# Causal mask of the score maxima put into the accumulator by two 64-column matmuls per head

## The chip, the cores and the metric

The kernel runs on one core of a Trainium2 chip. The metric is the device time of one execution in microseconds (us), the median of several runs. Engines are named as in the profile: PE is TensorE (PEld its weight loads), DVE is VectorE, ACT is ScalarE, POOL is GpSimd, SP is SyncE, which here issues most DMA transfers.

## The reference

Two layers work on x of shape (8, 512, 128). Each adds `s * silu(ffn)` to x, where s is an attention over the normalised x. The first attention uses squared scores in chunks, the second is an ordinary causal softmax attention with 16 query heads and 4 key heads of 8 values each; its feed-forward part sends each token to one of 8 experts. The change lies in the second attention:

```python
scores = jnp.einsum('bqhd,bkhd->bhqk', q, k) * scale
causal = jnp.triu(jnp.ones((s, s), dtype=bool), k=1)
scores = jnp.where(causal[None, None], -jnp.inf, scores)
w = jax.nn.softmax(scores, axis=-1)
out = jnp.einsum('bhqk,bkhd->bqhd', w, v).reshape(b, s, E)
```

For the softmax the kernel first finds the largest score of each query among the keys that it may see, then forms the exponentials with that maximum taken away.

## The kernel before

All engines run programs that are written out by hand, step by step. A turn has 40 steps and serves one batch element in the first layer, in `first_step`, and one in the second, in `second_step`; the second layer follows nine turns behind. The engines meet through semaphores only, and each takes its instructions in the written order.

**The maxima.** In the turn in which the second layer weighs batch t, PE also makes the maxima of batch t+1. Queries come in four blocks of 128 (i = 0 to 3), and block i needs 128(i+1) keys. A bank of PSUM holds the scores of 4, 2, 1 and 1 heads for i = 0, 1, 2, 3 (`HEADS_IN`), so that a batch needs 4 + 8 + 16 + 16 = 44 banks (`MAX_BANKS`), and three banks are in use in turn. Banks alternate between heads whose queries lie in partitions 0 to 47 and heads whose queries lie in partitions 64 to 111. `max_scores` fills a bank (lines 1015 to 1039): two matmuls at L1031 write the mask of the last 128 keys, -1e30 where a key lies behind its query, with an identity `ident_b` (64 of its rows for each half of the queries) as weights and `mask` as the moving operand; then one matmul for each head at L1035 adds the scores to it. DVE takes the maxima of each bank at L1662, PE transposes them at L1044 (event "m"), ACT and DVE turn them into two bf16 parts (L1277, L1670), and SP writes these as two more rows of the stacked queries (L738).

**What stands around it.** A pair of steps on PE is, in this order: the scores for the exponentials of one step (L1057), one bank of maxima, the same again for the next step, then `weigh` (L1076, the weights times the values) and the events of the step: projections of a later batch (L1003, L1005, L1011), the transposes L847 and L1085, and the expert tiles (L1110, L1117, L1125). ACT forms the exponentials at L1285, POOL zeroes the diagonal block's masked weights at L2007.

**What SP does in a turn.** It issues 24 copies at L730 that stack the parts of the projected queries and keys of a later batch, eight at L738, and for each expert tile a load of 578 KB at L746 (`fetch_weights`, a register load at L745 ahead of it), which L1117 on PE waits for. They stand in one queue in the written order.

**The constants.** POOL makes `mask` and `ident_b` once, in `second_masks` (from L1914) in step 1 of turn 0: two fills, then eight selects of 64 partitions. Behind them on POOL stand the selects of the first layer (L1866), which PE waits for at L838. PE waits for `masks_done` ahead of the first bank of maxima, DVE ahead of one small operation in turn 1.

Of the kernel before, what the change touches and what calls it, by code (L numbers as in the profile page):

```python
# [11 lines left out]
BF16 = mybir.dt.bfloat16  # L12
I32 = mybir.dt.int32

P = 128
# [34 lines left out]
BIG = -1e30  # L50
# [245 lines left out]
def wait_for(eng, count, b, k):  # L296

    eng.wait_ge(count.sem, count.after(b, k))
# [24 lines left out]
def program(nc, aps, out):  # L323
    with ExitStack() as ctx:
        sb = lambda name, shape, dt=F32: ctx.enter_context(nc.sbuf_tensor(name, shape, dt))
# [6 lines left out]
        rows = nc.dram_tensor("rows", (B * T, D), F32, kind="Internal").ap()  # L332
# [30 lines left out]
        w_kv = sb("w_kv", [D, 3 * KH * HD])  # L363
        gate_T = sb("gate_T", [D, E])
        b1_T = sb("b1_T", [P, E, EC])
        mask = sb("mask", [P, 2, P], BF16)
        ident_b = sb("ident_b", [P, 2, P], BF16)
        minus_half = sb("minus_half", [P, B * NB])
        number = sb("number", [P, TILES])
# [122 lines left out]
        masks_done = sem("masks_done")  # L492
# [308 lines left out]
        def _(pe):  # L801
# [213 lines left out]
            def max_scores(b, n):  # L1015

                i, h0 = MAX_BANKS[n]
                heads, keys = HEADS_IN[i], P * (i + 1)
                if n == 0:
                    wait_for(pe, stack_in, b, STACK2_IN - 1)  # L1020
                    if b == 0:
                        pe.wait_ge(masks_done, 10)
                if MB * b + n >= MR:
                    wait_for(pe, max_done, b, n - MR)
                else:
                    wait_for(pe, squares_done, B - 1, STEPS - RING + n)
                bank = mr[:, (MB * b + n) % MR, 0:heads * keys].rearrange("p (h k) -> p h k", h=heads)

                row = 64 * (h0 // GH)
                for half in range(2):  # L1030
                    pe.matmul(bank[:, :, keys - P:keys], ident_b[row:row + 64, half],  # L1031
                              mask[row:row + 64, half, None, :].to_broadcast([64, heads, P]),
                              start=(half == 0), stop=False, skip_group_check=True)
                for h in range(heads):
                    last = pe.matmul(bank[:, h, :],  # L1035
                                     q_stack[b % SBUFS][row:row + HALF_ROWS, (h0 + h) % GH, P * i:P * i + P],
                                     k_stack[b % SBUFS][row:row + HALF_ROWS, (h0 + h) % GH // KH, 0:keys],
                                     start=False, stop=True, skip_group_check=True)
                last.then_inc(max_made.sem, 1)
# [299 lines left out]
        def _(dve):  # L1339
# [247 lines left out]
            def first_step(t, step):  # L1587
# [23 lines left out]
                if batch(t) and step == DOWN_AT + 3:  # L1611
                    gate_f(t)
                if t == 1 and step == 4:
                    dve.wait_ge(masks_done, 12)
                    nc.vector.tensor_scalar(eighths[:], number[:, 0:E], 1.0 / E, None, ALU.mult).then_inc(eighths_done, 1)
                if t == 1 and step in SMALL_AT:
                    small_weights(SMALL_AT.index(step))
# [210 lines left out]
            for turn in ALL_TURNS:  # L1828
                for t1, t2, step in steps_of_turn(turn):
                    if t1 is not None:  # L1830
                        first_step(t1, step)
                    if t2 is not None:
                        second_step(t2, step)

        @block.gpsimd
        def _(pool):
            g = nc.gpsimd
# [74 lines left out]
                                     token[:, n:n + 1], None).then_inc(listed, 16)  # L1912

            def second_masks():  # L1914
                g.memset(mask[:], 0.0).then_inc(masks_done, 1)
                g.memset(ident_b[:], 0.0).then_inc(masks_done, 1)
                for tile_row in range(2):
                    rows = slice(64 * tile_row, 64 * tile_row + 64)
                    pool.wait_ge(masks_done, 2 + 4 * tile_row)
                    for half in range(2):  # L1920
                        g.affine_select(out=mask[rows, half], in_=mask[rows, half], compare_op=ALU.is_ge, fill=BIG,
                                        base=64 * half, pattern=[[-1, P]], channel_multiplier=1).then_inc(masks_done, 1)
                        g.affine_select(out=ident_b[rows, half], in_=ident_b[rows, half], compare_op=ALU.not_equal,
                                        fill=1.0, base=64 * half, pattern=[[-1, P]], channel_multiplier=1)\
                            .then_inc(masks_done, 1)
                pool.wait_ge(masks_done, 10)
                g.iota(number[:], [[1, TILES]], base=0, channel_multiplier=0, allow_small_or_imprecise_dtypes=True)\
                    .then_inc(masks_done, 1)
                g.iota(token[:], [[P, B * NB]], base=0, channel_multiplier=1).then_inc(masks_done, 1)
# [123 lines left out]
            def second_step(t, step):  # L2053
# [21 lines left out]
                for k in tiles_at(t, step, SEND):  # L2075
# [5 lines left out]
                            pattern=[[-1, P]], channel_multiplier=1).then_inc(ident_done, 1)  # L2081
# [43 lines left out]
```

## Time and profile before

| what | us |
|---|---|
| median of three runs | 855.62 |
| lowest and highest of the three | 853.86, 859.32 |
| the profiled execution | 854.77 |
| its span, first to last instruction | 853.0 |

The maxima run from 391 to 796 us of the span; the first 48 us of that stretch still hold the end of the first layer, the expert tiles begin at about 495 us. The profile says for each engine when it was busy, what each instruction waited for, and which chain of instructions ended last. TensorE's granted clock is given in tenths or as a share of full speed: 1.00 is 2.4 GHz, 0.5 is 1.2 GHz.

### The profile page before, as it was taken

The page shows a single profiled execution, that of the slowest core. Times are in us where ns is not written, and L with a number is a line of the kernel's source. Part 1 is how long each engine was busy: PE and PEld are TensorE (multiplying, and loading weights), DVE is VectorE, ACT ScalarE, POOL GpSimd, SP SyncE. Part 2 cuts the span into 40 slices and gives each one's busy share as a digit, 9 for nine tenths or more (in the row PEclk, how much of TensorE's full clock was granted, in tenths as well). Part 3 has the DMA queues.
Part 4 walks back from the last instruction along what each step waited for, and adds up shares of the span by engine and source line. Part 5 has one row for each costly group of instructions (what it writes and reads, how often), then busy time and mean ns, then how long its engine had stood idle before and what let it go on. Part 6 is the DMA issues. An engine that isn't in the chain of part 4 may idle for free.

```text
span 853.0 us, 16241 instructions
## 1 busy us (share of the span) xinstructions
PE 756.1 (89%) x5562; PEld 384.2 (45%) x5562; DVE 556.9 (65%) x1372; ACT 457.1 (54%) x919; POOL 484.8 (57%) x711
## 2 busy tenths in 40 slices
PE   3689899899999999889789799999999999899985
PEld 1224344444444444434344255555655556555511
DVE  4334646445454545446888688878888888778664
ACT  1456656566666576562034565555465565556682
POOL 4544637365656656573753755758566584354452
PEclk9699999999999999999758799999999999999965
DMA  2996747375766666621913233241432424312051
GB/s 80 125 148 70 91 66 77 68 89 75 90 83 75 87 75 88 75 47 41 235 29 46 92 54 123 91 131 71 117 125 94 126 74 116 131 69 108 25 149 49
DMA packets 73490, 76.83 MB, mean 90 GB/s; under 512 B 10473, under 2 KB 66146, under 8 KB 73408
## 3 DMA queue, kind: packets, MB, share of 16 engines
q1 hardware_dynamic: 68896, 70.75, 43.8%
q0 software_dynamic: 3552, 4.24, 1.9%
q10 hardware_dynamic: 960, 0.79, 0.8%
q8 instruction: 45, 0.74, 0.5%
q14 instruction: 37, 0.30, 0.2%
HBM read 13.37 MB, written 6.92 MB: 24 GB/s over the span
## 4 chain that ended last, share of the span: by engine, by line
PE 37%; DVE 8%; issue 4%; ACT 4%; POOL 3%; SPq 3%; DMA 2%; POOLq 0%; ACTq 0%; DVEq 0%
PE ring_mr_pv L1076 7%; PE av_er L1057 5%; PE ring_mr_pv L1035 4%; DVE ffn_stack L1662 4%; PE misc L1117 3%; PE misc L1125 3%; PE ring_mr_pv L1031 3%; ACT q_stack_probs L1285 2%; SPq L730 2%; PE misc L1003 2%; DMA token_list<-token,pos 1%; PE av_er L838 1%; PE misc L1085 1%; DVE prep_project L1653 1%; POOL q_stack_probs L2007 1%
## 5 line engine op out<-in xcount | busy, mean ns | idle before, releaser
L1174 ACT ACTIVATE squares_experts<-ring_mr_pv 128x512 f32<-128x512 f32 x320 | 183.1, 603 | 141.7 <-PE ring_mr_pv L822 135.6
L1285 ACT ACTIVATE q_stack_probs<-av_er 128x512 f32<-128x512 f32 x320 | 175.2, 596 | 140.0 <-PE av_er L1057 138.2
L1662 DVE TENSOR_REDUCE ffn_stack<-ring_mr_pv 128x1 f32<-128x512 f32 (+3 forms) x352 | 206.3, 633 | 18.3 <-PE ring_mr_pv L1035 15.4
L1866 POOL TENSOR_SCALAR_AFFINE_SELECT squares_experts<-squares_experts 128x640 f32<-128x640 f32 (+2 forms) x192 | 86.9, 482 | 125.5 <-ACT squares_experts L1174 125.3
L2007 POOL TENSOR_SCALAR_AFFINE_SELECT q_stack_probs<-q_stack_probs 128x512 f32<-128x512 f32 x128 | 82.4, 664 | 95.5 <-ACT q_stack_probs L1285 94.9
L822 PE MATMUL ring_mr_pv<-q_stack_probs,k_stack_tiles 96*128 96x512 bf16 (+3 forms) x512 | 112.1, 310 | 4.8 <-DMA q_stack_probs<-parts_rows 4.8
L1031 PE MATMUL ring_mr_pv<-mask,ident_b 64*128 64x128 bf16 (+2 forms) x704 | 109.8, 256 | 7.3 <-DVE ffn_stack L1662 6.8
L838 PE MATMUL av_er<-squares_experts,v_ones_stack 128*32 128x512 f32 (+3 forms) x1024 | 96.1, 448 | 6.8 <-POOL squares_experts L1866 6.8
L822 PEld LDWEIGHTS ring_mr_pv<-q_stack_probs,k_stack_tiles 96*128 96x128 bf16 x512 | 46.2, 103 | 80.0 <-issue 42.7
L879 PE MATMUL misc<-xnT_tanh,ffn_stack 128*128 128x512 f32 x96 | 53.9, 644 | 1.5 <-DVE ffn_stack L1380 0.7
L2049 POOL DMA_INDIRECT expert_out<-sg_tile_out,gate_route x39 | 41.7, 1070 | 23.0 <-DVE sg_tile_out L1717 16.0
L1362 DVE TENSOR_TENSOR prep_project<-misc,parts_rows 128x512 f32<-128x512 f32 x32 | 22.1, 691 | 48.9 <-ACT parts_rows L1188 48.9
L1031 PEld LDWEIGHTS ring_mr_pv<-mask,ident_b 64*128 64x128 bf16 x704 | 41.3, 96 | 24.6 <-DVE ffn_stack L1662 14.8
L1057 PE MATMUL av_er<-prep_project 50*128 50x512 bf16 x120 | 47.2, 416 | 4.6 <-DVE ffn_stack L1662 2.5
L1057 PE MATMUL av_er<-ffn_stack 50*128 50x512 bf16 x120 | 42.9, 415 | 6.8 <-ACT q_stack_probs L1285 5.8
L1117 PE MATMUL misc<-squares_experts,k_stack_tiles 128*128 128x128 f32 x312 | 44.3, 285 | 4.0 <-DVE ffn_stack L1670 2.1
L1117 PEld LDWEIGHTS misc<-squares_experts,k_stack_tiles 128*128 128x128 f32 x312 | 38.0, 191 | 20.1 <-issue 15.7
L1035 PE MATMUL ring_mr_pv<-ffn_stack 48*128 48x256 bf16 (+3 forms) x192 | 46.1, 326 | 0.0
L2038 POOL DMA_INDIRECT squares_experts<-rows,gate_route x39 | 40.9, 1048 | 7.5 <-issue 7.5
L1403 DVE COPY av_sb<-av_er 128x512 f32<-128x512 f32 x32 | 21.9, 686 | 35.1 <-PE av_er L838 35.1
L1125 PE MATMUL misc<-k_stack_tiles 128*128 128x128 f32 x312 | 42.2, 278 | 2.3 <-DVE ffn_stack L1670 2.3
L1035 PE MATMUL ring_mr_pv<-prep_project 48*128 48x256 bf16 (+3 forms) x192 | 44.1, 324 | 0.0
(219 smaller groups left out, 1398.6 us busy)
## 6 DMA issues: line engine op xcount, KB each, us to landing
k_stack_tiles<-squares_experts SPq DMA_DIRECT2D x39, 578.0 KB
q_stack_probs<-parts_rows SPq DMA_DIRECT2D x90, 128.0 KB
k_stack_tiles<-parts_rows SPq DMA_DIRECT2D x90, 128.0 KB
prep_project<-prep_project SPq DMA_DIRECT2D x36, 64.0 KB
ffn_stack<-prep_project SPq DMA_DIRECT2D x36, 64.0 KB
x_all<-L_attn_hidden_states SPq DMA_DIRECT2D x8, 256.0 KB, 8.4
rows<-sg_tile_out SPq DMA_DIRECT2D x8, 256.0 KB, 2.3
squares_experts<-L_ffn_W SPq DMA_DIRECT2D x1, 2048.0 KB
```

What stands on the lines that cost most here:

```text
L822: last = pe.matmul(ring[:, n % RING, col:col + w], k_stack1[0:PARTS * FD, h, P * j:P * j + P], q_stack1[0:PARTS * FD, h, P * j:T], start=T ...
L838: last = pe.matmul(av[32 * hh:32 * hh + 32, c % 2, P * j:T], v_ones1[:, j, 4 * c + hh, :], squares[:, c % 2, slot, col:col + T - P * j], s ...
L1031: pe.matmul(bank[:, :, keys - P:keys], ident_b[row:row + 64, half], mask[row:row + 64, half, None, :].to_broadcast([64, heads, P]), start= ...
L1035: last = pe.matmul(bank[:, h, :], q_stack[b % SBUFS][row:row + HALF_ROWS, (h0 + h) % GH, P * i:P * i + P], k_stack[b % SBUFS][row:row + HA ...
L1057: pe.matmul(er[:, n % ER].rearrange("p (h q) -> p h q", h=KH), k_stack[b % SBUFS][rows, g % 2, P * j:P * j + P], q_stack[b % SBUFS][rows, ...
L1117: last = pe.matmul(bank[:, P * c:P * c + P], w_tile[:, k % TRING, P * c:P * c + P], tileT[:], start=(c == 0), stop=True, skip_group_check= ...
L1125: last = pe.matmul(bank[:, 0:D], hid[:, c], w_tile[:, k % TRING, FE + D * c:FE + D * c + D], start=(c == 0), stop=(c == EC - 1))
L1174: nc.scalar.activation(squares[:, c % 2, slot], ring[:, n % RING], ACT.Square)\
L1285: nc.scalar.activation(probs[:, u % 2, group_at(n)].rearrange("p h q -> p (h q)"), er[:, n % ER], ACT.Exp, scale=EXP_SCALE).then_inc(exp_d ...
L1662: nc.vector.tensor_reduce(maxima[:, i, h0:h0 + heads], mr[:, (MB * b + n) % MR, 0:heads * keys].rearrange("p (h k) -> p h k", h=heads), AX ...
L1866: g.affine_select(out=view, in_=view, compare_op=ALU.is_ge, fill=0.0, base=0, pattern=pattern, channel_multiplier=-1).then_inc(masked1.sem, 1)
L2007: g.affine_select(out=view, in_=view, compare_op=ALU.is_ge, fill=0.0, base=0, pattern=[[0, KH], [1, P]], channel_multiplier=-1).then_inc(m ...
```

## The change

`mask` shrinks from 128 to 64 key columns for each half. The first of the two mask matmuls writes only the first 64 of the last 128 keys, with the mask of the first 64 queries; the second writes only the last 64 keys. Since all of the first 64 queries must be masked there, the last row of the second mask (partition 63 of each half) becomes -1e30 throughout, and in the second identity that row has ones for the first 64 queries and zeros for the others: the last query sees all its keys and needs no row. The number of matmuls on PE stays, and so do its waits, but for the count of `masks_done` that it waits for once. POOL makes the new rows by six more selects.

```diff
-        mask = sb("mask", [P, 2, P], BF16)
+        mask = sb("mask", [P, 2, P // 2], BF16)
...
-                        pe.wait_ge(masks_done, 10)
+                        pe.wait_ge(masks_done, 16)
...
                 for half in range(2):
-                    pe.matmul(bank[:, :, keys - P:keys], ident_b[row:row + 64, half],
-                              mask[row:row + 64, half, None, :].to_broadcast([64, heads, P]),
+                    begin = keys - P + 64 * half
+                    pe.matmul(bank[:, :, begin:begin + 64], ident_b[row:row + 64, half],
+                              mask[row:row + 64, half, None, :].to_broadcast([64, heads, 64]),
                               start=(half == 0), stop=False, skip_group_check=True)
...
-                    dve.wait_ge(masks_done, 12)
+                    dve.wait_ge(masks_done, 18)
...
                         g.affine_select(out=mask[rows, half], in_=mask[rows, half], compare_op=ALU.is_ge, fill=BIG,
-                                        base=64 * half, pattern=[[-1, P]], channel_multiplier=1).then_inc(masks_done, 1)
+                                        base=0, pattern=[[-1, 64]], channel_multiplier=1).then_inc(masks_done, 1)
...
-                pool.wait_ge(masks_done, 10)
+                for tile_row in range(2):
+                    rows = slice(64 * tile_row, 64 * tile_row + 64)
+                    pool.wait_ge(masks_done, 10 + 3 * tile_row)
+                    for view, fill in ((mask[rows, 1], BIG), (ident_b[rows, 1, 0:64], 1.0), (ident_b[rows, 1, 64:P], 0.0)):
+                        g.affine_select(out=view, in_=view, compare_op=ALU.is_ge, fill=fill, base=62,
+                                        pattern=[[0, 64]], channel_multiplier=-1).then_inc(masks_done, 1)
+                pool.wait_ge(masks_done, 16)
```

On PE this is a place in the first batch's maxima, where banks of two heads give way to banks of one head; the sizes are queries by heads by keys of what a matmul writes, before:

```order
L1005 MATMUL misc<-xn2T_all,w_kv 64x512
L949 MATMUL misc<-onehot,before 128x32
L951 MATMUL misc<-cum,ones 128x32
L1031 MATMUL ring_mr_pv<-mask,ident_b 128x2x128 x2
L1035 MATMUL ring_mr_pv<-prep_project 128x256 x2
L1031 MATMUL ring_mr_pv<-mask,ident_b 128x128 x2
L1035 MATMUL ring_mr_pv<-prep_project 128x384
```

and now, where the two lines of `max_scores` have become L1032 and L1036:

```order
L1005 MATMUL misc<-xn2T_all,w_kv 64x512
L949 MATMUL misc<-onehot,before 128x32
L951 MATMUL misc<-cum,ones 128x32
L1032 MATMUL ring_mr_pv<-mask,ident_b 128x2x64 x2
L1036 MATMUL ring_mr_pv<-prep_project 128x256 x2
L1032 MATMUL ring_mr_pv<-mask,ident_b 128x64 x2
L1036 MATMUL ring_mr_pv<-prep_project 128x384
```

Nothing has changed its place; each of the 704 mask matmuls writes half as many columns, and the weights that are loaded for it are as wide as before.

On POOL this is the end of `second_masks` with the first-layer selects behind it, before:

```order
L1921 AFFINE_SELECT mask<-mask 64x128
L1923 AFFINE_SELECT ident_b<-ident_b 64x128
L1927 IOTA number 128x39
L1929 IOTA token 128x32
L1866 AFFINE_SELECT squares_experts<-squares_experts 128x5x128
```

and now:

```order
L1926 AFFINE_SELECT mask<-mask 64x64
L1928 AFFINE_SELECT ident_b<-ident_b 64x128
L1935 AFFINE_SELECT mask<-mask 64x64
L1935 AFFINE_SELECT ident_b<-ident_b 64x64 x2
L1935 AFFINE_SELECT mask<-mask 64x64
L1935 AFFINE_SELECT ident_b<-ident_b 64x64 x2
L1938 IOTA number 128x39
L1940 IOTA token 128x32
L1867 AFFINE_SELECT squares_experts<-squares_experts 128x5x128
```

Six selects stand ahead of the two small fills and of the first layer's select.

## Rows read from the trace of the kernel before

**Rows 1.** The page's busy line, and the whole chain's shares by line.

```profile
PE 756.1 (89%) x5562; PEld 384.2 (45%) x5562; DVE 556.9 (65%) x1372; ACT 457.1 (54%) x919; POOL 484.8 (57%) x711
...
by line: PE ring_mr_pv L1076 7.0%; PE av_er L1057 5.1%; PE ring_mr_pv L1035 4.0%; issue 3.8%; DVE ffn_stack L1662 3.6%; PE misc L1117 3.5%; PE misc L1125 3.2%; PE ring_mr_pv L1031 2.8%; ACT q_stack_probs L1285 2.2%; SPq L730 1.9%; PE misc L
```

**Rows 2.** Windows: us, busy us of PE PEld DVE ACT POOL, PEclk, DMA share, GB/s.

```profile
391.00:440.00 49.00, 40.65 (x252) 20.09 (x249) 43.16 (x101) 5.72 (x14) 26.56 (x37) 0.74 0.56 126
440.00:490.00 50.00, 44.29 (x299) 18.09 (x297) 38.26 (x89) 24.59 (x48) 30.10 (x41) 0.74 0.26 60
490.00:800.00 310.00, 294.14 (x2550) 173.10 (x2546) 260.02 (x498) 171.81 (x361) 183.34 (x210) 1.00 0.31 100
```

**Rows 3.** Groups by form: mask matmuls, weights' rows*columns, moving shape, busy us, mean ns.

```profile
L1031 PE MATMUL ring_mr_pv<-mask,ident_b 64*128 64x128 bf16 x512 | 68.2, 228 | 7.1 <-DVE ffn_stack L1662 6.8
...
L1031 PE MATMUL ring_mr_pv<-mask,ident_b 64*128 64x256 bf16 x128 | 22.9, 290 | 0.2
...
L1031 PE MATMUL ring_mr_pv<-mask,ident_b 64*128 64x512 bf16 x64 | 19.6, 410 | 0.0
```

**Rows 4.** Timeline of PE (start, us), one pair of one-head banks.

```profile
621.74 0.39 PE L1057 MATMUL av_er<-prep_project 50*128 50x512 bf16 x1
621.74 0.28 PE L1031 MATMUL ring_mr_pv<-mask,ident_b 64*128 64x128 bf16 x2
621.86 0.32 PE L1035 MATMUL ring_mr_pv<-ffn_stack 48*128 48x384 bf16 x1
621.96 0.27 PE L1031 MATMUL ring_mr_pv<-mask,ident_b 64*128 64x128 bf16 x2
622.03 0.38 PE L1057 MATMUL av_er<-prep_project 50*128 50x512 bf16 x1
```

**Rows 5.** Timeline of PEld: two weight loads for mask matmuls, then one.

```profile
391.29 0.11 PEld L1031 LDWEIGHTS ring_mr_pv<-mask,ident_b 64*128 64x128 bf16 x2 [0.21 <-issue]
391.52 0.09 PEld L1035 LDWEIGHTS ring_mr_pv<-prep_project 48*128 48x128 bf16 x1
```

**Rows 6.** Chain, shares by line: 391:440, 440:490, 490:540, 540:590, 590:640, 690:740, 740:800.

```profile
by line: DVE ffn_stack L1662 17.2%; PE ring_mr_pv L1031 13.6%; PE ring_mr_pv L1035 12.0%; PE misc L1003 8.4%; DVE sg_tile_out L1447 7.7%; PE av_er L838 5.7%; PE misc L847 5.5%; DVE prep_project L1653 4.6%; issue 4.0%; PE misc L940 3.7%; PE 
by line: DMA token_list<-token,pos 24.2%; PE ring_mr_pv L1076 15.3%; PE av_er L1057 9.9%; PE ring_mr_pv L1035 8.8%; POOL q_stack_probs L2007 8.5%; PE ring_mr_pv L1031 8.5%; POOL token_list L1911 6.1%; issue 5.3%; ACT q_stack_probs L1285 4.6
by line: PE ring_mr_pv L1076 16.8%; PE av_er L1057 12.0%; PE misc L1117 10.2%; PE ring_mr_pv L1035 9.3%; PE misc L1125 7.7%; PE ring_mr_pv L1031 6.4%; DVE ffn_stack L1662 5.3%; issue 5.2%; PE misc L1003 4.2%; PE misc L1085 3.3%; ACT q_stack
by line: PE ring_mr_pv L1076 13.0%; PE av_er L1057 10.1%; PE misc L1125 9.9%; PE ring_mr_pv L1035 8.6%; DVE ffn_stack L1662 8.5%; PE misc L1117 8.3%; issue 6.0%; PE ring_mr_pv L1031 5.9%; PE misc L1003 4.3%; ACT q_stack_probs L1285 4.0%; DV
by line: PE ring_mr_pv L1076 15.9%; PE misc L1117 12.7%; PE av_er L1057 9.4%; issue 9.4%; PE ring_mr_pv L1035 7.9%; PE misc L1125 7.7%; PE ring_mr_pv L1031 5.3%; DVE ffn_stack L1662 4.3%; PE misc L1003 4.2%; PE misc L1085 3.2%; PE misc L109
by line: SPq L730 32.0%; PE misc L1117 8.8%; PE misc L1125 7.1%; PE ring_mr_pv L1076 7.1%; SPq L738 6.7%; DMA k_stack_tiles<-squares_experts 6.4%; SPq L745 5.9%; issue 5.7%; PE ring_mr_pv L1035 5.4%; PE av_er L1057 4.9%; SPq L746 2.5%; PE r
by line: PE ring_mr_pv L1076 18.3%; PE av_er L1057 12.8%; PE misc L1117 12.1%; PE misc L1125 10.8%; PE ring_mr_pv L1035 9.4%; DVE ffn_stack L1662 7.2%; ACT q_stack_probs L1285 6.5%; issue 5.6%; PE ring_mr_pv L1031 4.2%; PE misc L1085 2.9%; 
```

**Rows 7.** SP issues two tile loads; PE uses one; a load on the chain.

```profile
621.75 1.83 SPq L746 DMA_DIRECT2D k_stack_tiles<-squares_experts  x2
...
625.24 1.16 PE L1117 MATMUL misc<-squares_experts,k_stack_tiles 128*128 128x128 f32 x8
...
727.46 3.19 DMA k_stack_tiles<-squares_experts
```

**Rows 8.** Timeline of POOL around the masks, and PE's wait behind it.

```profile
33.54 0.28 POOL L1921 TENSOR_SCALAR_AFFINE_SELECT mask<-mask 64x128 bf16<-64x128 bf16 x1 [0.15 <-POOL ident_b L1916]
33.79 0.28 POOL L1923 TENSOR_SCALAR_AFFINE_SELECT ident_b<-ident_b 64x128 bf16<-64x128 bf16 x1
...
35.96 0.16 POOL L1929 IOTA token<- 128x32 int32 x1
37.30 1.36 POOL L1866 TENSOR_SCALAR_AFFINE_SELECT squares_experts<-squares_experts 128x640 f32<-128x640 f32 x3 [1.18 <-ACT squares_experts L1174]
...
45.15 1.07 PE L838 MATMUL av_er<-squares_experts,v_ones_stack 128*32 128x512 f32 x8 [2.67 <-POOL squares_experts L1866]
```

## The prediction

> **What bounds the kernel now.** I read the page's busy line first, then the chain of work that ended last, then the stretches in which the maxima are made, and last single places in the timelines. PE is busy 89% of the span and the next engine 65% [rows 1]. Busy time of pipelined matmuls overlaps, so the chain decides: over the whole span the mask matmuls L1031 hold 2.8% of it, 23.9 of 853.0 us [rows 1]. That is all that the change can shorten; their busy time (68.2 + 22.9 + 19.6 = 110.7 us, [rows 3]) is no measure of it.
>
> The stretch of the maxima has three parts [rows 2]. From 391 to 440 DVE is busy 43.2 of 49 us and TensorE was granted 0.74 of its clock, a mixture of 1.2 and 2.4 GHz. From 440 to 490 the clock is 0.74 too, and 24.2% of the chain is one landing of the token list [rows 6]. From 490 to 800 the clock is 1.00 throughout, PE is busy 294 and DVE 260 of 310 us: PE leads and DVE is close behind.
>
> **What one mask matmul costs.** In a pair of one-head banks [rows 4] the first mask matmul starts at 621.74 and the scores behind the two of them at 621.86, so each takes 0.06 us of the PE's time. The scores for the exponentials start at 621.74 as well: heads in the lower and in the upper partitions run side by side, and a pair of banks pays its mask once, not twice. At 2.4 GHz 128 columns are 128 / 2.4 = 53 ns, so nearly all of the 0.06 is columns. The three forms agree: 228, 290 and 410 ns for 128, 256 and 512 columns [rows 3] are 0.48 and 0.47 ns for each column more, the same for the form of two heads, which writes two separate pieces, as for the one in one piece. So the shorter pieces of the new form should cost nothing extra.
>
> With 64 columns a mask matmul is bounded from below by half, 0.03 us (27 ns of columns and what is fixed), and from above by the old 0.06, if the load of its weights, which stays 128 columns wide, held it up. Two such loads take 0.11 us together where one takes 0.09 [rows 5], so the second begins some 0.02 us behind the first. I take 0.033, which is near the lower end, because 0.02 lies below it: 45% of the mask's time goes. A loss is excluded, since no instruction is added on PE and none is longer.
>
> Of weight loads the Trainium skill ("TensorE: Matmul & The Clock Gate", section "Back-to-back issue gap") says that in a stream of load and matmul pairs matmuls of 128 columns come about 81 ns apart, since the load limits them. The 0.06 us here [rows 4] is shorter than that, so at 128 columns the trace does not bear it out; by that rule the one-head banks would gain nothing, and the sum would be that of the first rival.
>
> **The sum, stretch by stretch.** Mask time on the chain is share times length [rows 6], 45% of it goes, and then I take off what another engine would keep.
> - 391 to 440: 13.6% of 49 = 6.7 us, 3.0 us less. DVE's idle time here is only 49 - 43.2 = 5.8 us, and DVE's lines hold at least 29.5% of the chain (17.2 + 7.7 + 4.6). I take 1.8.
> - 440 to 490: 8.5% of 50 = 4.3, 1.9 less. Most of it lies ahead of the landing of the token list, which is shifted with it; I take 1.5.
> - 490 to 540: 6.4% = 3.2, 1.4 less; I take 1.2. 540 to 590: 5.9% = 3.0, 1.3 less; I take 1.0, since DVE's L1662 holds 8.5% of that chain.
> - 590 to 740, three turns: here SP limits the gain. In the turn of 590 SP issues two tile loads from 621.75 on, a load takes 3.19 us on the chain, so it lands at 624.94, and PE uses it at 625.24 [rows 7]: 0.3 us to spare. SP's queue of copies ahead of it does not shorten when PE does, so what PE gains earlier in the turn ends in a wait at L1117. Between 690 and 740 SP already leads, with 32.0% for L730 alone. I take 0.7 for the first of the three (5.3% of 50 = 2.7, 1.2 less, the 0.3 and then the later part of the turn), 0.5 for the second and 0.4 for the third.
> - 740 to 800, with no more copies of a later batch: 4.2% of 60 = 2.5, 1.1 less; I take 0.9.
>
> Together 1.8 + 1.5 + 1.2 + 1.0 + 0.7 + 0.5 + 0.4 + 0.9 = 8.0 us.
>
> **What it adds.** The six selects on POOL start 0.25 us apart, as those of 64 x 128 do [rows 8]: 1.5 us, and two more waits of POOL on itself at 0.15 us, 0.3. The first-layer select at 37.30 waited 1.18 us for ACT, so 0.6 us of the 1.8 comes out behind it, some 0.1 less for the smaller fill. POOL then works with hardly a pause until PE, which waits 2.67 us for it at 45.15. The bounds are nothing (all in the idle time) and 0.9 us; I take 0.5. PE and DVE wait for the higher counts of `masks_done` long after POOL has reached them, so these waits cost nothing; queued behind POOL's longer piece are its selects and splits of the first layer, and that is the 0.5.
>
> Net 7.5 us. The profiled execution took 854.77 us (1.8 outside its span), so 847.3 against it; the median of the runs, 855.62, lies 0.85 higher, and 848.1 is my forecast for the median, 0.9% faster. A measurement of this kernel tells about 1%, here 8.6 us, from no change: faster begins below 847.1 and slower above 864.2.
>
> **Rivals.**
> - Weight loads hold the short matmuls. Then only banks of four and two heads gain. A batch has 4, 8 and 32 banks with 512, 256 and 128 mask columns a matmul: 2048, 2048 and 4096 columns, so half of the 8.0 is left, 4.0 - 0.5 = 3.5: 852.1. For it: the load is unchanged. Against it: the 0.02 us between two loads [rows 5].
> - DVE and SP take over wherever the clock is full. Then the first two stretches and the last remain, 1.8 + 1.5 + 0.9 - 0.5 = 3.7: 851.9. For it: 260 of 310 us of DVE [rows 2], and SP's 32.0%. Against it: from 490 to 590 PE's lines still lead the chain by far [rows 6].
> - The whole chain shortens: half of 23.9 is 11.9, less 0.5: 844.2. It needs the copies on SP to have room and DVE never to lead.
> - Slower, by the clock. If PE, with less to do in a turn, paused enough that TensorE were granted 1.2 GHz where it now has 2.4, every piece of PE on the chain there would double. PE's lines that can be read hold 70% of the chain from 490 to 540 [rows 6], so half a turn, 25 us, at the lower level costs 17.5 us: 848.1 + 17.5 = 865.6. It makes the kernel slower by 1% from (7.5 + 8.6) / 0.70 = 23 us at 1.2 GHz on. For it: where PE waits for DVE, from 391 to 490, the clock is 0.74 [rows 2]. Against it: from 490 on it has been 1.00 for 310 us with PE busy 95%, and the change takes some 1.7 us out of a turn of 50 (8192 mask columns fewer in a batch, two halves side by side, at 2.4 GHz).
>
> The Trainium skill (same page, "What's actually happening") calls the lower clock the default, which activity lifts. The rows of 391 to 490 agree in that PE waits there and has 0.74; whether 1.7 us of a turn matter no run here shows yet.
>
> **How the numbers follow.** The forecast, a gain of 6 to 10 us, gets 0.52; it lies across the 1% line and I split it 0.20 faster and 0.32 same. The whole chain gets 0.16, all faster. The weight loads get 0.12 and DVE with SP 0.12, both same. The clock gets 0.08, of which 0.06 is slower and 0.02, for a shorter spell of it, same. So faster 0.36, same 0.58, slower 0.06. The range takes in the whole chain at 844.2 and both small gains at 852; its ends, 843.8 and 853.6, leave room for the spread of a median and leave the clock out.
>
> **What would show it.** L1032 with 64 columns starts some 0.03 us apart and its share of the chain falls from 2.8% to about 1.5%. The turns of 490 and 540 shorten by about 1 us, those of 590 to 740 by about half of that, with new waits of L1117 on the tile load. L838 near 45 us starts 0.5 us later. PEclk stays 1.00 from 490 to 800. The forecast is wrong if the mask matmuls still start 0.06 apart, if the three SP turns gain as much as the others, or if the clock falls in a stretch where it was full.

## The result, and the profile after

The changed kernel takes 847.75 us, median of 10 runs (844.33 to 855.71); the kernel before, run beside it, 857.79 (852.16 to 859.35). The ratio is 0.9898, with an interval of 0.9873 to 0.9923: some 8.7 us or 1.0% faster. The forecast of 848.1 us lies 0.35 us from the median. That it comes so close is in part luck: the forecast started from a median of 855.62 us, and its gain of 7.5 us taken from the 857.79 of here would give 850.3. Besides, two of its terms missed by over 3 us in opposite directions, as the table below shows.

The busy line of the page of after, and the page's shares of the whole chain by line, against [rows 1]:

```profile
PE 738.6 (87%) x5562; PEld 373.2 (44%) x5562; DVE 558.2 (66%) x1372; ACT 455.0 (54%) x919; POOL 485.0 (57%) x717
...
by line: SPq L730 5.6%; PE ring_mr_pv L1077 5.6%; issue 4.8%; DVE ffn_stack L1663 3.2%; PE misc L1126 2.9%; PE misc L1118 2.9%; PE ring_mr_pv L1036 2.9%; PE av_er L1058 2.8%; POOL q_stack_probs L2018 2.1%; ACT q_stack_probs L1286 1.8%; SPq 
```

The mask, L1032 now, is no longer among the first ten (the forecast had 1.5% for it, the tenth has 1.8%), and SP's copies L730 have gone from 1.9% to 5.6%, the first place. The whole chain runs through SP's queue for 10% of the span now, where it was 3%, so a line's share of it no longer measures that line's work alone. The mask matmuls by form in after, against [rows 3]:

```profile
L1032 PE MATMUL ring_mr_pv<-mask,ident_b 64*128 64x64 bf16 x512 | 57.8, 198 | 7.9 <-DVE ffn_stack L1663 7.7
L1032 PE MATMUL ring_mr_pv<-mask,ident_b 64*128 64x128 bf16 x128 | 17.4, 230 | 0.5
L1032 PE MATMUL ring_mr_pv<-mask,ident_b 64*128 64x256 bf16 x64 | 12.3, 290 | 0.8 <-DVE ffn_stack L1663 0.8
```

The forms of 128 and 256 columns cost what the same columns cost before (228 and 290 ns), so two pieces of 64 are no dearer than one of 128. The timeline of PE in after (start and length in us) shows the pair of one-head banks that stood in [rows 4]:

```profile
616.77 0.39 PE L1058 MATMUL av_er<-prep_project 50*128 50x512 bf16 x1
616.77 0.23 PE L1032 MATMUL ring_mr_pv<-mask,ident_b 64*128 64x64 bf16 x2
616.84 0.33 PE L1036 MATMUL ring_mr_pv<-ffn_stack 48*128 48x384 bf16 x1
617.00 0.19 PE L1032 MATMUL ring_mr_pv<-mask,ident_b 64*128 64x64 bf16 x1
617.01 0.38 PE L1058 MATMUL av_er<-prep_project 50*128 50x512 bf16 x1
```

The scores start 0.07 us behind the first of the two mask matmuls, where it was 0.12: 0.035 each, the forecast said 0.033. The second L1058 starts 0.24 us behind the first instead of 0.29, so the pair is 0.05 us shorter, the mask time of one bank and not of two. The windows of after, against [rows 2]:

```profile
391.00:440.00 49.00, 39.17 (x250) 18.92 (x242) 44.02 (x101) 7.27 (x16) 25.83 (x35) 0.71 0.54 126
440.00:490.00 50.00, 41.26 (x293) 16.26 (x292) 35.99 (x83) 23.11 (x46) 29.57 (x41) 0.74 0.26 60
490.00:800.00 310.00, 287.35 (x2559) 166.05 (x2558) 261.03 (x500) 173.45 (x368) 185.88 (x213) 0.99 0.31 100
```

The last clock reads 0.99 where it was 1.00: in this profile there is a stretch at 1.2 GHz, 3.4 us from 725.3 on, that was not there.

To compare turns, the table takes the start of each batch's first matmul of L1058 (L1057 before) from the trace; a turn runs from one batch's to the next one's. "First max" is the start of the first L1663 (L1662), and "end" the last instruction. Three profiles of each kernel are given, the second and third from the experiments.

| stretch, us | before | before, 2nd | before, 3rd | after | after, 2nd | after, 3rd | mean change | forecast |
|---|---|---|---|---|---|---|---|---|
| start to first max | 392.99 | 390.70 | 394.29 | 389.39 | 390.01 | 388.77 | -3.3 | +0.5 |
| to the first exponentials | 46.23 | 46.18 | 47.04 | 45.20 | 45.22 | 45.22 | -1.3 | -1.8 |
| turn of 440 | 50.95 | 47.87 | 51.06 | 53.78 | 50.08 | 51.53 | +1.8 | -1.5 |
| turn of 490 | 49.34 | 49.34 | 49.34 | 47.97 | 47.98 | 47.97 | -1.4 | -1.2 |
| turn of 540 | 53.36 | 53.36 | 53.36 | 51.96 | 51.96 | 51.96 | -1.4 | -1.0 |
| turn of 590 | 51.37 | 51.37 | 51.38 | 51.32 | 51.42 | 51.09 | -0.1 | -0.7 |
| turn of 640 | 54.76 | 54.77 | 54.77 | 54.22 | 54.23 | 54.25 | -0.5 | -0.5 |
| turn of 690 | 50.75 | 50.88 | 50.85 | 51.90 | 51.86 | 50.21 | +0.5 | -0.4 |
| turn of 740 | 49.47 | 49.47 | 49.47 | 48.02 | 48.03 | 48.02 | -1.4 | -0.9 |
| rest to the end | 53.82 | 53.70 | 53.49 | 52.53 | 52.76 | 53.50 | -0.7 | none |

Three things are to be explained: the first stretch, in which no mask matmul stands ahead of its last microseconds, holds 3.3 of the 7.8 us; the turn of 590 gains next to nothing and that of 690 loses; the turn of 440 wanders.

### The profile page after: what moved, and what is told of

The parts are those of the page before. It is cut to its first block, busy times and chain, and to the rows that moved or that the text cites. A ratio compares the mean times of both kernels' runs of the same rounds, so it can differ in the third digit from the quotient of the medians.

```text
span 846.3 us, 16251 instructions
## 1 busy us (share of the span) xinstructions
PE 738.6 (87%) x5562; PEld 373.2 (44%) x5562; DVE 558.2 (66%) x1372; ACT 455.0 (54%) x919; POOL 485.0 (57%) x717
## 3 DMA queue, kind: packets, MB, share of 16 engines
q0 software_dynamic: 3552, 4.24, 2.0%
## 4 chain that ended last, share of the span: by engine, by line
PE 27%; SPq 10%; DVE 7%; POOL 7%; issue 5%; ACT 3%; DMA 3%; POOLq 0%; DVEq 0%; ACTq 0%
SPq L730 6%; PE ring_mr_pv L1077 6%; DVE ffn_stack L1663 3%; PE misc L1126 3%; PE misc L1118 3%; PE ring_mr_pv L1036 3%; PE av_er L1058 3%; POOL q_stack_probs L2018 2%; ACT q_stack_probs L1286 2%; SPq L632 2%; DMA token_list<-token,pos 1%; PE av_er L838 1%; SPq L738 1%; PE misc L1003 1%; PE misc L1086 1%
## 5 line engine op out<-in xcount | busy, mean ns | idle before, releaser
L1663 DVE TENSOR_REDUCE ffn_stack<-ring_mr_pv 128x1 f32<-128x512 f32 (+3 forms) x352 | 205.6, 631 | 11.3 <-PE ring_mr_pv L1036 8.9
L822 PE MATMUL ring_mr_pv<-q_stack_probs,k_stack_tiles 96*128 96x512 bf16 (+3 forms) x512 | 109.8, 305 | 4.5 <-DVE prep_project L1363 4.5
L838 PE MATMUL av_er<-squares_experts,v_ones_stack 128*32 128x512 f32 (+3 forms) x1024 | 97.3, 452 | 7.9 <-POOL squares_experts L1867 7.9
L1032 PE MATMUL ring_mr_pv<-mask,ident_b 64*128 64x64 bf16 (+2 forms) x704 | 87.1, 212 | 9.2 <-DVE ffn_stack L1663 8.5
L1032 PEld LDWEIGHTS ring_mr_pv<-mask,ident_b 64*128 64x128 bf16 x704 | 39.8, 96 | 32.8 <-DVE ffn_stack L1663 20.6
L1118 PE MATMUL misc<-squares_experts,k_stack_tiles 128*128 128x128 f32 x312 | 45.2, 289 | 5.2 <-DMA k_stack_tiles<-squares_experts 3.0
L1058 PE MATMUL av_er<-prep_project 50*128 50x512 bf16 x120 | 45.8, 421 | 3.7 <-ACT q_stack_probs L1286 1.7
L1118 PEld LDWEIGHTS misc<-squares_experts,k_stack_tiles 128*128 128x128 f32 x312 | 38.8, 195 | 21.2 <-issue 16.7
L1058 PE MATMUL av_er<-ffn_stack 50*128 50x512 bf16 x120 | 41.0, 403 | 7.6 <-ACT q_stack_probs L1286 6.1
L1036 PE MATMUL ring_mr_pv<-ffn_stack 48*128 48x128 bf16 (+3 forms) x192 | 45.6, 326 | 0.0
L1036 PE MATMUL ring_mr_pv<-prep_project 48*128 48x256 bf16 (+3 forms) x192 | 43.0, 322 | 0.0
```

The lines of the kernel that those rows point to most:

```text
L822: last = pe.matmul(ring[:, n % RING, col:col + w], k_stack1[0:PARTS * FD, h, P * j:P * j + P], q_stack1[0:PARTS * FD, h, P * j:T], start=T ...
L838: last = pe.matmul(av[32 * hh:32 * hh + 32, c % 2, P * j:T], v_ones1[:, j, 4 * c + hh, :], squares[:, c % 2, slot, col:col + T - P * j], s ...
L1032: pe.matmul(bank[:, :, begin:begin + 64], ident_b[row:row + 64, half], mask[row:row + 64, half, None, :].to_broadcast([64, heads, 64]), st ...
L1036: last = pe.matmul(bank[:, h, :], q_stack[b % SBUFS][row:row + HALF_ROWS, (h0 + h) % GH, P * i:P * i + P], k_stack[b % SBUFS][row:row + HA ...
L1058: pe.matmul(er[:, n % ER].rearrange("p (h q) -> p h q", h=KH), k_stack[b % SBUFS][rows, g % 2, P * j:P * j + P], q_stack[b % SBUFS][rows, ...
L1118: last = pe.matmul(bank[:, P * c:P * c + P], w_tile[:, k % TRING, P * c:P * c + P], tileT[:], start=(c == 0), stop=True, skip_group_check= ...
```

## The experiments

**The constants alone.** The kernel before with six more selects on POOL, at the place where the change has its six; the mask matmuls keep 128 columns, and the new rows add nothing to any score.

```diff
-                pool.wait_ge(masks_done, 10)
...
+                    for view, fill in ((mask[rows, 1, 64:P], 0.0), (ident_b[rows, 1, 0:64], 1.0), (ident_b[rows, 1, 64:P], 0.0)):
+                        g.affine_select(out=view, in_=view, compare_op=ALU.is_ge, fill=fill, base=62,
+                                        pattern=[[0, 64]], channel_multiplier=-1).then_inc(masks_done, 1)
+                pool.wait_ge(masks_done, 16)
```

> Only the longer making of the constants on POOL; the mask matmuls stay 128 columns wide and mask the same. Theory (PE's mask columns are the gain, the constants cost 0.5 us): 0 to 0.9 us slower than before, the same within its interval. Rival (the gain comes ahead of the maxima, where the profile of the changed kernel is already 3.5 us earlier): 3 to 4 us faster than before, and the first bank of maxima near 388 us of the span instead of 391.

Measured: 0.999 (0.9958 to 1.0023), so nothing can be told from no change; the interval takes in the 0.5 us of the forecast and also a gain of 3.6 us. The later start of L838 is not to be seen: PE's wait there did grow, in after, from 2.67 us [rows 8] to 3.78, but that matmul started at 44.55, 45.25 and 44.54 us in three profiles of after, at 44.37 in this kernel's and at 45.15, 44.33 and 45.57 in three of before. They lie up to 1.2 us apart within one kernel, so 0.5 us is not excluded by them. The matmul in after:

```profile
44.55 1.93 PE L838 MATMUL av_er<-squares_experts,v_ones_stack 128*32 128x512 f32 x8 [3.78 <-POOL squares_experts L1867]
```

The one profile of this kernel had its first maximum at 389.89 us, within the range of after and ahead of all three of before, and lost that again in the turn of 440 (54.51 us, TensorE's clock 0.71). At first I took both for the wandering of the clock; the last experiment speaks against that for the first.

**Which banks gain.** The 64 columns only in the banks of four and two heads, and only in the banks of one head. Both keep the six selects.

```diff
-                    begin = keys - P + 64 * half
+                    lo, hi = (64 * half, 64 * half + 64) if heads > 1 else (0, P)
```

> 64 columns only in the banks of four and two heads (half of the columns that the change removes), one-head banks stay at 128; the constants are made as in the change. Theory: about half of the gain, 3.5 to 5 us faster than before. Rival (weight loads hold the 64-column matmuls of one head): all of the gain, 8 to 9 us faster.

> 64 columns only in the one-head banks. Theory: about half of the gain, 3.5 to 5 us faster than before, somewhat less than the many-head half because the one-head banks lie partly behind SP's queue; start to start of the mask matmuls about 0.03 us. Rival (weight loads hold them): 0.5 us slower to no change, and still about 0.06 us from start to start.

Measured: 0.9925 (0.9901 to 0.9949), 6.4 us, and 0.9946 (0.9914 to 0.9977), 4.6 us. The first lies between theory and rival, and both kernels hold whatever the six selects bring, so the totals do not decide. The turns tell it without the first stretch. In those of 490, 540 and 740 the many-headed banks alone take off 0.96, 0.86 and 0.86 us, the one-head banks alone 0.42, 0.54 and 0.58; the sums, 1.38, 1.40 and 1.44, are what the whole change takes off in each. So the two parts add up where PE leads, and the one-head banks do gain. The timeline of PE in the one-head kernel shows the weight loads holding nothing up, with 64 columns the scores again 0.07 us behind the first mask matmul:

```profile
616.55 0.23 PE L1032 MATMUL ring_mr_pv<-mask,ident_b 64*128 64x64 bf16 x2
616.62 0.33 PE L1036 MATMUL ring_mr_pv<-ffn_stack 48*128 48x384 bf16 x1
```

Sixteen pairs of one-head banks at 0.05 us would be 0.8 us a turn; 0.42 to 0.58 arrive. Either another wait of the turn takes the rest, or not every pair saves its 0.05 us; these runs do not tell which.

**SP's queue.** The changed kernel, and the kernel before, with the 24 copies of a later batch (L730) over 16 steps instead of 12, so that fewer stand in SP's queue ahead of a tile load.

```diff
-                if batch(t + 2) and at <= step < at + 12:
-                    stack(t + 2, 2 * (step - at))
-                    stack(t + 2, 2 * (step - at) + 1)
+                late = t + 2 >= EARLY
+                if batch(t + 2) and at <= step < at + (16 if late else 12):
+                    k = step - at
+                    for n in range(3 * k // 2, 3 * (k + 1) // 2) if late else (2 * k, 2 * k + 1):
+                        stack(t + 2, n)
```

> The changed kernel with SP's 24 stacking copies of a late batch spread over 16 steps of the turn instead of 12, so that tile loads stand behind fewer of them. Theory (SP's queue takes the gain of three turns away): 1 to 2.5 us faster than the changed kernel, that is 10 to 11 us faster than before, and the tile load that now lands at the moment of use (0.1 us to spare in three turns) lands 1 us or more ahead. Rival (SP is no limit, DVE is): the same as the changed kernel, 8 to 9 us faster than before.

> The kernel before with SP's copies spread as in e4, mask matmuls still 128 columns wide. If SP's queue only took away what PE gained (theory), the spread alone is worth little here, 0.5 to 2 us faster than before, and the change is then worth 10 to 12 us on top of it. Rival (SP's queue cost that much before the change as well, and the two gains only add up): 4 to 5.5 us faster than before, as in e4 against the changed kernel, and the change is worth 8 to 9 us either way.

Measured: 0.9844 (0.981 to 0.9878) for the first, 840.42 us, and 0.9941 (0.9907 to 0.9974) for the second. The quotient of the two, 0.9902, is nearly the 0.9898 of the change by itself: in the totals the two gains add up, as the rival had it. The turns are finer. With the copies spread, the mask change takes off 6.2 us in the six turns from 490 to 800 (307.09 to 300.85), without it 3.7 (309.05 to 305.39): 2.6 us less, or 1.9 less by the mean of after's three profiles. They lie in two turns: that of 590, where the change takes off 0.69 us with the copies spread (51.37 to 50.68) and 0.05 without (51.37 to 51.32), and that of 690, where it takes off 0.84 with them spread (48.78 to 47.94) and adds 1.15 without (50.75 to 51.90).

In the turn of 590 PE waits for the tile load in after, for 0.61 us (0.70 and 0.38 in the other two profiles), and not in before. SP issued the six copies ahead of that load in 5.04 us, the last of them in 1.47 instead of 0.67:

```profile
611.39 5.04 SPq L730 DMA_DIRECT2D parts_rows<-prep_project  x6
```

In the kernel of the last experiment below, in which SP's copies stand as in the changed kernel, they took 4.24 us; PE did not wait for the tile, and the turn took 50.68 us, as with the copies spread:

```profile
614.34 4.24 SPq L730 DMA_DIRECT2D parts_rows<-prep_project  x6
```

So here it is one slow copy that took the gain; why it was slow is not shown. In the turn of 690 the row that decides is a wait, which was 1.9 us in before. Waits of PE in that turn, of after (total us, times, longest us):

```profile
PE misc L1118 <- DMA k_stack_tiles<-squares_experts: 2.4, 1, 2.4
PE misc L1118 <- DVE ffn_stack L1671: 1.0, 2, 0.8
```

and of the changed kernel with the copies spread, where L1118 is L1120, the first row is gone:

```profile
PE misc L1120 <- DVE ffn_stack L1673: 1.0, 2, 0.8
```

**The mask taken away.** The changed kernel without the two mask matmuls: the maxima are taken over all keys of the diagonal block, the first scores matmul starts the accumulation, and the exponentials are masked behind it as before. With the copies as they are, and spread.

```diff
-                for half in range(2):
-                    begin = keys - P + 64 * half
...
-                                     start=False, stop=True, skip_group_check=True)
+                                     start=(h == 0), stop=True, skip_group_check=True)
```

> The changed kernel without the two mask matmuls: the maxima are then taken over all keys of the diagonal block (the causal mask of the maxima is left out; 704 matmuls fewer). Theory (PE's time in this stretch still counts, less what SP and DVE keep): another 4 to 7 us faster than the changed kernel, 12 to 16 us faster than before. Rival (DVE and SP bound the stretch by now): within 2 us of the changed kernel, 8 to 11 us faster than before.

> The kernel of e6 (no mask matmuls, the causal mask of the maxima left out) with SP's copies spread as in e4. Theory (SP keeps part of what PE gives up): 5 to 8 us faster than e4, 18 to 21 us faster than before. Rival (DVE is the next bound): within 2 us of e4, 13 to 15 us faster than before.

Measured: 0.9912 (0.988 to 0.9945), no better than the change itself, and 0.9804 (0.9759 to 0.985), 838.96 us. The other half of the mask's time comes off in part where PE leads (47.20 us instead of 47.97 in the turn of 490, 50.87 instead of 51.96 in that of 540), and is lost in the turns of SP: TensorE's clock falls three times between 640 and 755 (3.4, 6.8 and 3.4 us at 1.2 GHz), and the turn of 690 takes 52.40 us. With the copies spread it takes 47.28. Against the changed kernel with the copies spread, the total of this one is 0.9959, some 3.4 us less, between the 5 to 8 of theory and the 2 of the rival. The windows of the kernel without mask (columns as in rows 2):

```profile
590.00:690.00 100.00, 90.09 (x641) 46.55 (x641) 84.87 (x161) 53.42 (x112) 63.85 (x71) 0.98 0.34 112
690.00:790.00 100.00, 90.39 (x663) 46.62 (x662) 82.79 (x163) 55.16 (x117) 49.19 (x60) 0.95 0.28 97
```

**The same kernels again.** Two more profiles of each, unaltered, to see which stretches wander.

> The changed kernel unaltered, for a second profile. Two theories of what lies beyond the full-clock turns. (a) The stretches at a mixed clock (start to the first maximum, the turn from the first to the second batch's exponentials, the end) wander by 2 to 4 us from profile to profile of one kernel: then the turn from the first to the second batch comes out away from 53.78 by more than 1 us, or the first maximum away from 389.45. (b) They are set by the kernel: both come back within 0.5 us. By either, the six turns behind come back within 0.1 us each (47.97, 51.96, 51.32, 54.22, 51.90, 48.02), the fifth of them with TensorE at 1.2 GHz for about 3.4 us.

> The kernel before unaltered, for a second profile. (a) The turn from the first to the second batch comes out away from 50.95 by more than 1 us, or the first maximum away from 392.99 (the kernel with more selects, whose PE program is the same, had 54.51 and 390.03); (b) both within 0.5 us. By either, the six turns behind come back within 0.1 us each (49.34, 53.36, 51.37, 54.76, 50.75, 49.47) with a clock of 1.00.

> The changed kernel a third time, as the second: by (a) the first turn and the first maximum differ among the three by over 1 us, by (b) by less than 0.5; the six turns behind repeat within 0.1 us each.

> The kernel before a third time, as the second: by (a) the first turn and the first maximum differ among the three by over 1 us, by (b) by less than 0.5; the six turns behind repeat within 0.1 us each.

They took 845.34 and 844.25 us (after), 849.39 and 856.83 (before); the table above has their stretches. The turn of 440 ranges over 3.2 and 3.7 us within one kernel, as theory (a) says, and what differs is the clock: the profile of before with 47.87 us had 0.85 of it, the others 0.71 to 0.76. Of the first maximum (a) holds too, with 3.6 us among the three profiles of before and 1.2 among those of after. One more thing came out: the third profile of after had no stretch at 1.2 GHz in the turn of 690. Windows of that turn, first of after, then of its third profile:

```profile
693.90:745.80 51.90, 46.12 (x418) 27.63 (x418) 41.15 (x81) 27.66 (x59) 24.10 (x29) 0.97 0.34 112
```

```profile
691.15:741.36 50.21, 44.54 (x421) 26.07 (x419) 41.21 (x81) 27.96 (x60) 24.11 (x29) 1.00 0.36 118
```

The timelines show where the two part, again first after, then its third profile:

```profile
722.13 1.83 SPq L746 DMA_DIRECT2D k_stack_tiles<-squares_experts  x2
725.42 1.78 PEld L1118 LDWEIGHTS misc<-squares_experts,k_stack_tiles 128*128 128x128 f32 x8 [3.23 <-issue]
725.45 2.05 PE L1118 MATMUL misc<-squares_experts,k_stack_tiles 128*128 128x128 f32 x8 [2.35 <-DMA k_stack_tiles<-squares_experts]
```

```profile
718.94 1.83 SPq L746 DMA_DIRECT2D k_stack_tiles<-squares_experts  x2
722.23 0.97 PEld L1118 LDWEIGHTS misc<-squares_experts,k_stack_tiles 128*128 128x128 f32 x8 [3.10 <-issue]
722.26 1.13 PE L1118 MATMUL misc<-squares_experts,k_stack_tiles 128*128 128x128 f32 x8 [2.23 <-DMA k_stack_tiles<-squares_experts]
```

SP issues the load at the same point of its queue and PE waits alike, 2.35 and 2.23 us; behind the one wait the eight matmuls take 2.05 us, behind the other 1.13. That is the clock's lower level against the higher, and it costs 1.7 us of the turn. The length of the wait alone does not decide: the second profile of after waited 2.25 us and fell, and a wait of 2.06 us stood ahead of a fall in the kernel with 64 columns in the many-headed banks and ahead of none in the second profile of before.

**The six rows made late.** The changed kernel; POOL makes the six new rows in turn 7 of the first layer (at 359.6 us) instead of ahead of its first select in turn 0. Until then POOL's program is as long as in the kernel before. In the edit, `mask_rows` stands for the six selects, which are taken out of `second_masks`.

```diff
+                if t == 7 and step == at[0]:
+                    pool.wait_ge(listed, 16 * NB * (t - 2))
+                    mask_rows()
+                    pool.wait_ge(masks_done, 18)
...
```

> The changed kernel, but POOL makes the six new rows in turn 7 of the first layer instead of ahead of its first select in turn 0. Four profiles with the old start of POOL's program put the first layer's third turn at 45.98 to 47.91 us, its sixth at 43.82 to 44.69 and the first maximum at 390.7 to 395.2; nine profiles with six more selects there, one of them with the old mask, put them at 45.25 to 45.66, 43.36 and 388.5 to 390.6. (a) If the place of the six selects does that, the third turn comes back at over 45.9, the sixth at over 43.7, the first maximum at over 390.7, and the ratio to the kernel before at about 0.993 to 0.994 instead of 0.990. (b) If anything else of the kernels does it, 45.3, 43.4, 389 to 390.6 and a ratio of 0.990. The six turns of full clock behind 490 stay as in the changed kernel by either.

Measured: 0.9972 (0.9948 to 0.9995), 851.36 us, apart from the 0.9898 of the change; the profile has the first maximum at 394.12 us, the first layer's third turn at 45.76 us and its sixth at 45.85 (a turn of the first layer runs from one batch's first matmul of L838 to the next one's). So the place of the selects matters, as theory (a) says. But this is not the old state come back. The third turn stays short of its 45.9, and the sixth is 1.2 to 2.0 us longer than in any of the four profiles with the old start (three of before, one of before with the copies spread), with a stretch of 3.4 us at 1.2 GHz from 287.2 on that none of them has there. The last turn ahead of the first maximum takes 37.15 us, some 0.9 more than the 35.9 to 36.2 of other profiles with as much time at 1.2 GHz in it; POOL makes the rows in that turn. So the late place costs something of its own. Nor does the first maximum alone tell the two groups apart: it comes at 390.70 to 395.12 us in the four profiles with the old start and at 388.37 to 390.72 in the nine with the selects ahead. Of the six turns from 490 to 800, five are those of the changed kernel within 0.15 us (47.96, 51.96, 54.23, 51.77, 48.02), and that of 590 is the 50.68 us told above.

The rows show what comes and goes. DVE's multiplication by "up", in the first layer's third turn, in the third profile of before, where no instruction of the program is found that ends the wait ("remote"):

```profile
148.01 0.68 DVE L1380 SCALAR_TENSOR_TENSOR ffn_stack<-ffn_stack,misc 128x512 f32<-128x512 f32 x1
149.93 0.69 DVE L1388 TENSOR_TENSOR ffn_stack<-misc,ffn_stack 128x512 f32<-128x512 f32 x1 [1.24 <-remote]
```

In the third profile of after it has no wait:

```profile
146.92 0.67 DVE L1381 SCALAR_TENSOR_TENSOR ffn_stack<-ffn_stack,misc 128x512 f32<-128x512 f32 x1
147.69 0.69 DVE L1389 TENSOR_TENSOR ffn_stack<-misc,ffn_stack 128x512 f32<-128x512 f32 x1
```

With the rows made late a wait is back, of 0.87 us; but the kernel with the six selects ahead and the old mask has one of 0.77 us there as well:

```profile
148.74 0.69 DVE L1389 TENSOR_TENSOR ffn_stack<-misc,ffn_stack 128x512 f32<-128x512 f32 x1 [0.87 <-remote]
```

PE waits for this DVE instruction, in the third profile of before at L930:

```profile
150.68 0.70 PE L930 MATMUL misc<-wqb,wa_T 64*128 64x256 f32 x2 [0.81 <-DVE ffn_stack L1388]
```

In three of the four profiles with the old start of POOL's program the clock then falls for 3.4 us. The windows of that turn, of the third profiles of before and of after:

```profile
132.69:180.46 47.77, 43.53 (x300) 20.62 (x304) 23.92 (x85) 27.90 (x54) 27.34 (x49) 0.96 0.62 79
```

```profile
131.89:177.15 45.26, 41.83 (x300) 20.05 (x296) 23.91 (x84) 27.88 (x54) 27.48 (x49) 1.00 0.64 84
```

| first layer, us | third turn | sixth turn | DVE's wait in the third |
|---|---|---|---|
| four profiles with the old start of POOL's program | 45.98 to 47.91 | 43.82 to 44.69 | 0.91 to 1.43 |
| six selects, old mask (one profile) | 45.66 | 43.36 | 0.77 |
| six selects, new mask or none (eight profiles) | 45.25 to 45.28 | 43.35 to 43.46 | none |
| new mask, selects late (one profile) | 45.76 | 45.85 | 0.87 |

## Why the prediction was right in the total, and where its steps missed

**What a mask matmul costs** held: 0.035 us against 0.033, no charge for the pieces, and a pair of banks pays once. The rival of the weight loads falls with it, and with the one-head kernel's turns. The Trainium skill ("TensorE: Matmul & The Clock Gate", section "Back-to-back issue gap") puts matmuls of 128 columns about 81 ns apart in a stream of load and matmul pairs. This case's trace does not agree: they are 0.06 us apart at 128 columns [rows 4], and 0.035 at 64 behind weight loads that are as wide as before.

**The turns in which PE leads** (490, 540, 740) gained 1.4 us each, where I took 1.2, 1.0 and 0.9. I had taken off too much for DVE: its share of the chain grew (L1663 at 14.3% of the chain of after from 490 to 540), yet of the 1.4, 1.3 and 1.1 us that stood in the sum ahead of that nothing was kept.

**The turns of SP** were read rightly from the copies and the tile load, and mis-sized: in the mean 0.1 and 0.5 us gained and 0.5 lost, where I took 0.7, 0.5 and 0.4. The first had 0.7 us to gain, as forecast, and shows it in the kernel with the rows made late; in the changed kernel it met a slow copy of SP, which the forecast did not have. In the turn of 690 the wait on the tile, 1.9 to 2.1 us before, became 2.2 to 2.4, and TensorE fell to 1.2 GHz for 3.4 us in two of three profiles: the slower rival, in a small form, at the place where PE waits longest in the turn and not, as I had argued, anywhere that PE has less to do. "PEclk stays 1.00 from 490 to 800" is the sign that did not hold, and the forecast's last sentence calls it wrong "if the clock falls in a stretch where it was full". The rival of DVE and SP holds for SP alone, and in its turns alone; with the copies spread 6.2 us come off in the six turns, more than the 4.7 forecast for them.

**440 to 490** (1.5 taken) came out 1.8 us longer in the mean. It can't be settled: one kernel's profiles differ there by over 3 us with the clock. **391 to 440** gave 1.3 us for the 1.8.

**The constants** are the step that failed. "Queued behind POOL's longer piece are its selects and splits of the first layer, and that is the 0.5" names a cost of 0.5 us; in its place the first stretch became 3.3 us shorter, in the mean of three profiles. What the narrower mask by itself is worth comes out differently by three ways. With the six selects ahead in both kernels it is 0.9898 against 0.999, or 7.8 us (about 4 to 11), near the 8.0 of the sum. With the selects moved behind the first stretch the kernel keeps only 0.28% (0.05 to 0.52%), or some 2.4 us, to which the cost of the late place is to be added: 0.9 us in the last turn ahead of the first maximum and at least 1.2 in the sixth. In the profiles all stretches behind the first maximum together give 7.8 - 3.3 = 4.5 us, or 6.3 without the turn of 440. So the mask holds between some 4.5 and 8 us of the 8.7, and the rest goes with the place of the selects.

What is shown is that this place matters (0.9972 and 0.9898, with intervals apart), and that the first layer's sixth turn goes with it. For the third turn it is not shown, since the wait of 0.77 us is there with the selects ahead too, when the mask is the old one. Why six short selects should act on turns so much later is not shown either. The selects alone shortened both turns in their one profile; the 0.9958 to 1.0023 of their 12 runs neither shows nor excludes the 3.3 us.

## What to carry to other kernels

Read a saved piece of PE off the chain turn by turn, and ask of each turn which queue was next to late: here some 1.4 us arrived whole in each of three turns and became a wait in two, with a lower clock behind it in one, until SP's copies were spread. (In the totals the spread adds about as much to the kernel before, 0.9941, as to the changed one, 0.9844 against 0.9898.) A wait of PE can cost more than itself: what stood behind one of 2.35 us ran at 1.2 GHz, and the turn lost 1.7 us by it. And where a total agrees with the forecast, still compare the stretches that the change should not touch: take several profiles, and put the added instructions elsewhere to see what their mere place does.

## What was not expected of the hardware

Two kernels that differ in where POOL makes six selects of some 0.2 us each, at 35 us or at 359.6, differ in turns that begin 100 and 230 us behind the earlier place: by 0.5 us in the first layer's third turn and by 2.5 in its sixth. One thing in the traces moves with it: an 8 KB load of instructions. It starts 0.1 us ahead of the sixth turn in the kernel before and with the rows made late, and 3.3 us ahead of it in the changed kernel and with the selects alone. DMA queues in a stretch of 2 us around it (packets, MB, share of the 16 engines), with the rows made late, 264.2 to 266.2 us, where the turn starts at 265.20:

```profile
q14 instruction: 1, 0.01, 3.1%
```

The Trainium skill ("Runtime: NRT & Kernel Launch", section "Instruction fetch mechanics") says that the engines' sequencers fetch their program in blocks by DMA and that crossing a block is mostly hidden. No run here shows what such a load costs, and whether it is what DVE waits for was not tried.
